# Gated cross-attention block on one core: reordered front, output products inside piece 2, and batch 1's q1 tiles transposed by DMA

**Trace summary.** One profiled execution on the slowest core, in us unless ns is written; L12 is line 12 of the kernel. 1 busy time (PEld: TensorE's weight loads), 2 busy tenths in 40 slices (PEclk: granted clock), 3 DMA queues, 4 the chain that ended last, 5 costly groups with the idle time before them and its releaser, 6 DMA issues.

```text
span 194.1 us, 3047 instructions
## 1 busy us (share of the span) xinstructions
PE 176.0 (91%) x1130; PEld 153.6 (79%) x1130; DVE 113.3 (58%) x281; ACT 83.4 (43%) x124; POOL 73.9 (38%) x89
## 2 busy tenths in 40 slices
PE   0394899999899799999999799999999999999992
PEld 0392444768799799999974359999999999999991
DVE  1676976889769986847894472593512503503303
ACT  2089950485795476595581104320520520500300
POOL 3343002870101395665899689036500500500400
PEclk9999999999999999999999999999999999999999
DMA  6999999499230009020011000000202002002003
GB/s 227 312 396 392 378 407 379 134 370 373 106 107 6 0 24 282 23 108 2 0 51 60 0 0 3 0 0 0 111 0 108 0 3 108 2 0 108 5 0 108
DMA packets 9471, 22.78 MB, mean 117 GB/s; under 512 B 743, under 2 KB 2151, under 8 KB 9456
## 3 DMA queue, kind: packets, MB, share of 16 engines
q1 hardware_dynamic: 9442, 22.58, 31.6%
q10 hardware_dynamic: 14, 0.00, 0.0%
HBM read 18.39 MB, written 4.19 MB: 116 GB/s over the span
## 4 chain that ended last, share of the span: by engine, by line
PE 69%; DVE 10%; POOL 8%; ACT 5%; issue 3%; DMA 2%; ACTq 1%; DVEq 0%; POOLq 0%
PE bank L962 15%; PE bank L964 15%; PE bank L963 15%; PE bank L840 9%; POOL colacc L377 7%; PE bank L950 3%; DMA rt<-in_L_xattn_x_zp_dram 2%; PE bank L922 2%; DVE st L598 2%; PE bank L990 2%; PE bank L898 2%; PE bank L983 2%; PE bank L827 2%; PE bank L985 2%; PE bank L984 1%
## 5 line engine op out<-in xcount | busy, mean ns | idle before, releaser
L962 PE MATMUL bank<-WTh,lnTh 128*128 128x388 f32 (+1 forms) x192 | 67.4, 351 | 0.0
L964 PE MATMUL bank<-WTh,lnTl 128*128 128x388 f32 (+1 forms) x192 | 65.1, 339 | 0.0
L963 PE MATMUL bank<-WTl,lnTh 128*128 128x388 f32 (+1 forms) x192 | 65.0, 338 | 0.0
L394 POOL TENSOR_TENSOR xs<-xs,tb 128x1024 f32<-128x1024 f32 x8 | 19.4, 2422 | 46.1 <-ACT xs L449 46.1
L962 PEld LDWEIGHTS bank<-WTh,lnTh 128*128 128x128 f32 x192 | 36.2, 188 | 0.6 <-DVE lnTl L654 0.2
L963 PEld LDWEIGHTS bank<-WTl,lnTh 128*128 128x128 f32 x192 | 36.2, 189 | 0.0
L964 PEld LDWEIGHTS bank<-WTh,lnTl 128*128 128x128 f32 x192 | 36.2, 189 | 0.0
L840 PE MATMUL bank<-q,q1T 128*128 128x512 bf16 x128 | 30.4, 379 | 1.7 <-ACT q1T L457 1.3
L690 DVE SCALAR_TENSOR_TENSOR xs<-bank,con,xs 128x250 f32<-128x250 f32 (+2 forms) x24 | 12.7, 568 | 20.6 <-PE bank L985 17.1
L840 PEld LDWEIGHTS bank<-q,q1T 128*128 128x128 bf16 x128 | 12.1, 98 | 15.6 <-ACT q1T L457 1.9
L388 POOL TENSOR_TENSOR xs<-xs,colbc 128x512 f32<-128x512 f32 x14 | 18.0, 1313 | 16.7 <-DVE xs L640 11.9
(11 more groups left out here) (98 smaller groups left out, 226.9 us busy)
## 6 DMA issues: line engine op xcount, KB each, us to landing
xs<-in_x_dram SPq DMA_DIRECT2D x8, 512.0 KB, 7.2
landing<-in_ctx_dram SPq DMA_DIRECT2D x8, 512.0 KB, 10.8
ring<-in_ctx_dram SPq DMA_DIRECT2D x8, 512.0 KB, 6.3
out_dram<-xs SPq DMA_DIRECT2D x7, 512.0 KB, 2.6
ring<-in_L_ffn_W_base_dram SPq DMA_DIRECT2D x4, 512.0 KB, 12.3
landing<-in_L_ffn_W_base_dram SPq DMA_DIRECT2D x4, 512.0 KB, 15.5
ring<-in_L_ffn_A_w_dram SPq DMA_DIRECT2D x1, 512.0 KB, 11.6
ring<-in_L_ffn_B_w_dram SPq DMA_DIRECT2D x1, 512.0 KB, 3.9
```

What stands on the lines that cost most here:

```text
L394: nc.gpsimd.tensor_tensor(xs[:, t, :], xs[:, t, :], tb[:, :], ALU.add).then_inc(xb_ready, 1)
L962: mm(o, hi, WTh[:, k, a:b], start=(k == 0), stop=False, skip_group_check=True)
L963: mm(o, hi, WTl[:, k, a:b], start=False, stop=False, skip_group_check=True)
L964: ins = mm(o, lo, WTh[:, k, a:b], start=False, stop=(k == KT - 1), skip_group_check=True)
```

**Old kernel.**

- three runs: 195.85, 196.91, 991.76 us (median 196.91)
- profiled execution, its own time: 195.89 us
- its span: 194.1 us
- busy, share of the span: PE 91%, PE weight load 79%, DVE 58%, ACT 43%, POOL 38%
- granted TensorE clock: full in all 40 slices
- chain that ended last, by engine: PE 69%, DVE 10%, POOL 8%, ACT 5%, issue 3%, DMA 2%
- longest waits of PE: 6.2 us for the first parameters; 1.8 us for q1 rounded by DVE; 1.6 us for the other parameters; 1.3 us for a q1T copy by ACT; 1.1 us for BTl in tile 0; 1.0 us for colacc

**Reference program.**

```python
# x (2, 512, 1024), ctx (2, 1024, 1024), all float32
def fake_quant(x, s, z): return (clip(round(x / s + z), 0, 255) - z) * s
x = x + tanh(g_xattn) * (fake_quant(layernorm(x), x1_scale, x1_zp)      # "q1": 512 x 1024 for each batch
                         @ fake_quant(ctx, x2_scale, x2_zp))            # "q2": 1024 x 1024 for each batch
n = layernorm(x)
base = n @ W_base.T + b_base
gate = softmax(n @ W_gate.T); thr = sigmoid(n @ W_thr + b_thr) * 0.125
w = relu(gate - thr); w = w / sum(w)                                    # 8 experts; a zero sum counts as 1
h = einsum('nd,erd->ner', n, A_w)                                       # rank 16
out = x + tanh(g_ffn) * (base + 2.0 * einsum('ner,ne,eor->no', h, w, B_w))
```

**Modification.** In the front, the copy of the scales out of PSUM goes from VectorE to ScalarE; VectorE takes the LayerNorm moments of tiles 0 and 1 ahead of the reciprocals; the factor 1/scale goes into the coefficients on GpSimd instead of on VectorE; ScalarE makes the q1 tiles earlier in its list; and all four copies to `q1T` are made by VectorE. In the second part, the output products of pieces 0 and 1 are issued in the middle of piece 2 for every tile but tile 0. The four q1 tiles of batch 1 are no longer transposed by TensorE (`flip_q1`) and copied by ScalarE; SyncE's queue issues four DMA transposes from `q1` to `q1T`, behind the stores of tiles 0 and 1. Some context tiles of batch 1 are quantised and rounded one place earlier. The parts of the diff left out below take away `NR1` and the old bank numbers and copy function, add the new semaphores, adjust counts of `coefs`, and change the signature of `combined`.

```diff
...
@@ -271,6 +267,13 @@
                 else:
                     dst, src = source(key)
                     sp.dma_start(dst, src).then_inc(slot_loaded[s], 16)
+
+            def transpose_q1(t):
+                m = t % MT
+                sp.wait_ge(q1_ready, t + 1)
+                if m == 0:
+                    sp.wait_ge(prod_ready, NH * MT)
+                sp.dma_start(q1T[:, :, m * P:(m + 1) * P], q1[:, t % 2, :], transpose=True).then_inc(q1_transposed[m], 16)
 
             for t in range(MT):
                 load_x(t)
@@ -293,6 +296,12 @@
                 if t < T - 1:
                     sp.wait_ge(out_part, NP * (t + 1))
                     sp.dma_start(out[b, m * P:(m + 1) * P, :], xs[:, t, :]).then_inc(s_stored, 16)
+                    if t + 3 == A1_AFTER:
+                        transpose_q1(MT)
+                        transpose_q1(MT + 1)
+                        transpose_q1(MT + 2)
+                    if t + 2 == A1_AFTER:
+                        transpose_q1(MT + 3)
                 else:
                     for i, (_, c, n) in enumerate(outp):
                         sp.wait_ge(out_part, NP * t + i + 1)
@@ -355,11 +364,13 @@
                 ve, y, c, scale, bias = [cf[:, i, t, n:n + 1] for n in range(5)]
                 if i == 0:
                     link(nc.gpsimd.tensor_tensor(y, ve, mhalf[:, :], ALU.pow))
-                    nc.gpsimd.tensor_tensor(scale, y, R1, ALU.mult).then_inc(coefs[i], 1)
-                    nc.gpsimd.tensor_scalar(bias, c, y, Z1, ALU.mult, ALU.add).then_inc(coefs[i], 1)
+                    if t == 0:
+                        pool.wait_ge(s_recip, 1)
+                    link(nc.gpsimd.tensor_tensor(scale, y, R1, ALU.mult))
+                    nc.gpsimd.tensor_scalar(bias, c, scale, Z1, ALU.mult, ALU.add).then_inc(coefs[i], 1)
                 else:
                     link(nc.gpsimd.tensor_tensor(scale, ve, mhalf[:, :], ALU.pow))
-                    nc.gpsimd.tensor_tensor(bias, c, scale, ALU.mult).then_inc(coefs[i], 2)
+                    nc.gpsimd.tensor_tensor(bias, c, scale, ALU.mult).then_inc(coefs[i], 1)
 
             n_add = [0]
 
@@ -393,7 +404,6 @@
                 pool.wait_ge(row_added, t + 1)
                 nc.gpsimd.tensor_tensor(xs[:, t, :], xs[:, t, :], tb[:, :], ALU.add).then_inc(xb_ready, 1)
 
-            pool.wait_ge(s_recip, 1)
             for m in range(MT):
                 ln_coefs(0, m)
             add_columns(0)
...
@@ -492,17 +493,19 @@
                 nc.scalar.activation(gt[:, j, 8:8 + E], g[:, P:P + E], ACT.Exp, bias=gt[:, j, 1:2],
                                      accum_out=gt[:, j, 4:5]).then_inc(exp_ready, 1)
 
+            act.wait_ge(scales_spread, 1)
+            nc.scalar.copy(prm[:, 0:4], bank[1][:, 256:260]).then_inc(scales_copied, 1)
             affine_q1(0)
+            affine_q1(1)
             act.wait_ge(s_recip, 2)
             affine_ctx(0)
-            affine_q1(1)
-            copy_q1T(0)
+            affine_q1(2)
             affine_ctx(1)
-            copy_q1T(1)
-            affine_q1(2)
             affine_q1(3)
             affine_ctx(2)
-            act.wait_ge(s_prm, 2)
+            act.wait_ge(params_spread, 1)
+            nc.scalar.copy(prm[:, 4:7], bank[2][:, 0:3]).then_inc(s_prm, 1)
+            act.wait_ge(s_prm, 1)
             nc.scalar.activation(TGX, GX, ACT.Tanh).then_inc(s_tanh, 1)
             nc.scalar.activation(TGF, GF, ACT.Tanh).then_inc(s_tanh, 1)
             for c in range(3, CPB):
@@ -549,18 +552,14 @@
                     affine_q1(MT + 1)
                     affine_ctx(CPB)
                     affine_ctx(CPB + 1)
+                    affine_ctx(CPB + 2)
                 if t + 2 == A1_AFTER:
                     affine_q1(MT + 2)
                     affine_q1(MT + 3)
-                    copy_q1T(MT)
-                    copy_q1T(MT + 1)
-                    affine_ctx(CPB + 2)
                     affine_ctx(CPB + 3)
+                    affine_ctx(CPB + 4)
                 if t + 1 == A1_AFTER:
-                    affine_ctx(CPB + 4)
                     affine_ctx(CPB + 5)
-                    copy_q1T(MT + 2)
-                    copy_q1T(MT + 3)
                     affine_ctx(CPB + 6)
                     affine_ctx(CPB + 7)
                     scale_columns(1, 0)
@@ -608,11 +607,13 @@
                 mean, var = mv[:, i, t, 0:1], mv[:, i, t, 1:2]
                 link(nc.vector.bn_aggr(mv[:, i, t, :], st[:, t, :, :].rearrange("p a b -> p (a b)")))
                 nc.vector.tensor_scalar(cf[:, i, t, 0:1], var, EPS, None, ALU.add).then_inc(moments[i], 1)
-                nc.vector.tensor_scalar(cf[:, i, t, 2:3], mean, -1.0 if i else NR1, None, ALU.mult).then_inc(moments[i], 1)
+                nc.vector.tensor_scalar(cf[:, i, t, 2:3], mean, -1.0, None, ALU.mult).then_inc(moments[i], 1)
 
             def round_q1(t):
                 dve.wait_ge(q1_affine, t + 1)
-                if t >= 2:
+                if t >= MT + 2:
+                    dve.wait_ge(q1_transposed[t - 2 - MT], 16)
+                elif t >= 2:
                     dve.wait_ge(flipped, flip_no["q1", t - 2] + 1)
                 nc.vector.tensor_scalar(q1[:, t % 2, :], q1u[:, t % 2, :], -CENTRE, None, ALU.add).then_inc(q1_ready, 1)
 
@@ -690,26 +691,20 @@
                     nc.vector.scalar_tensor_tensor(out=part, in0=bank[3 * j + i][:, a:a + n], scalar=TGF, in1=part,
                                                    op0=ALU.mult, op1=ALU.add).then_inc(out_part, 1)
 
-            for h in range(NH):
-                half_stats(0, 0, h)
-            half_stats(0, 1, 0)
-            dve.wait_ge(scales_spread, 1)
-            link(nc.vector.tensor_copy(prm[:, 0:4], bank[1][:, 256:260]))
+            ln_moments(0, 0)
+            ln_moments(0, 1)
+            dve.wait_ge(scales_copied, 1)
             nc.vector.reciprocal(R1, S1).then_inc(s_recip, 1)
-            dve.wait_ge(s_recip, 1)
-            link(nc.vector.tensor_scalar(NR1, R1, -1.0, None, ALU.mult))
-            ln_inputs(0, 0)
             nc.vector.reciprocal(R2, S2).then_inc(s_recip, 1)
-            ln_moments(0, 1, (1,))
+            ln_moments(0, 2)
             round_q1(0)
-            ln_moments(0, 2)
+            ln_moments(0, 3)
             round_q1(1)
+            copy_q1T(0)
             round_ctx(0)
-            dve.wait_ge(params_spread, 1)
-            nc.vector.tensor_copy(prm[:, 4:7], bank[2][:, 0:3]).then_inc(s_prm, 2)
-            ln_moments(0, 3)
+            copy_q1T(1)
+            round_q1(2)
             round_ctx(1)
-            round_q1(2)
             copy_q1T(2)
             round_q1(3)
             round_ctx(2)
@@ -762,14 +757,12 @@
                 if t + 1 < T:
                     split_lo(("ln", t + 1, 0))
                     split_lo(("ln", t + 1, 1))
-                if t + 1 == A1_AFTER:
-                    round_ctx(CPB + 2)
                 split_lo(("hw", t, 0))
                 if t == 0:
                     ln_moments(1, 2)
-                    ln_moments(0, MT)
                     for key in late[12:]:
                         split_lo(key)
+                    ln_moments(0, MT)
                     ln_moments(0, MT + 1)
                     ln_moments(1, 3)
                 if t == A1_AFTER:
@@ -783,9 +776,10 @@
                     round_q1(MT + 1)
                     round_ctx(CPB)
                     round_ctx(CPB + 1)
+                    round_ctx(CPB + 2)
                 if t + 1 == A1_AFTER:
+                    round_q1(MT + 3)
                     round_ctx(CPB + 3)
-                    round_q1(MT + 3)
                     round_ctx(CPB + 4)
                     round_ctx(CPB + 5)
                 finish(t)
@@ -828,7 +822,11 @@
                 ins.then_inc(flipped, 1)
 
             def row_sums(b):
-                pe.wait_ge(q1T_copied, (b + 1) * MT)
+                if b == 0:
+                    pe.wait_ge(q1T_copied, MT)
+                else:
+                    for done in q1_transposed:
+                        pe.wait_ge(done, 16)
                 pb = flip_bank(("rows", b))
                 for m in range(MT):
                     for k in range(KT):
@@ -857,7 +855,7 @@
                     pe.wait_ge(q2_ready, b * NH * CPH + k2 + 1)
                     for m in range(MT):
                         if k2 == 0:
-                            pe.wait_ge(q1T_copied, b * MT + (1 if m == 0 else MT))
+                            pe.wait_ge(q1_transposed[m], 16)
                         if k2 == 0 and m == 3:
                             pe.wait_ge(out_part, NP * (A1_AFTER - 1) + 1)
                         for k in (2 * k2, 2 * k2 + 1):
...
@@ -966,6 +964,8 @@
                         pe.wait_ge(x1_part, NH * MT)
                     if weights and k:
                         flip_weight(weights.pop(0))
+                    if middle and k == KT // 2:
+                        middle()
                 if i == 0:
                     ins.then_inc(g_ready, 1)
 
```

(35 more changed lines are left out.)

**Outcome.** Faster: a run takes 2.3% less time than it did.

The changed kernel takes 191.66 us (median of four runs, 191.60 to 191.73). Against the runs of the kernel before (195.39 to 196.91; the run of 991.76 us stands apart from all others and is left out) the ratio is 0.977, with an interval from 0.975 to 0.980: about 4.4 us faster, or 2.3%.

A forecast was written before the change was run, and what follows sets the result against it. TensorE, busy 91% of the span, was taken to bound the kernel. Gains of 2.3 us (front), 1.5 (batch 1) and 0.2 (end) sum to 4.0, from about 196.3 to 192.3 us, range 190.0 to 197.5.

The forecast's parts named there:

- Front: Start of the kernel: q1 of tile 0 about 1.3 us earlier, last q1T copy at about 19 us, 2.3 us gained.
- Batch 1: Second batch's stage: TensorE loses 32 transposes, about 1.75 us; wait for column sums grows, POOL moves too; net 1.5 us gained.
- DMA transposes: Transposes of the second batch's q1 tiles: estimated 4 us, some 5 us free for the last, so not late.
- the case against it: Last transposes by DMA take about 12 us from issue to landing, holding up the product: 207 us; slower given 0.15.
- End: Output products moved in the last part: TensorE's sum unchanged, first two pieces finished and stored earlier, worth 0.2 us.

**Why the prediction was right, and where its steps missed.**

The forecast was 192.3 us with a range of 190.0 to 197.5, and the kernel took 191.66, 4.4 us less than before by the ratio of 0.977. The main cause of that is the new order of the front. With the front alone the kernel took 193.35 us against 196.19, 2.8 us less, and in the changed kernel's trace the second part of tile 0 begins 3.2 us earlier. Most of the rest is batch 1's transposes leaving TensorE and ACT: with them put back the changed kernel was 1.2 us slower. The 0.4 us that are left are no more than the uncertainty of these comparisons, about 0.5 us.

- Front. The forecast was q1 of tile 0 about 1.3 us earlier, TensorE's two waits of 1.31 and 1.26 us mostly gone, the last copy to q1T at about 19 us, and 2.3 us gained in all. The two waits went as forecast: TensorE's longer waits between 12 and 22 us came to 1.23 us instead of 3.44. But the gain was forecast too small; it was 2.8 us in the run and 3.2 in the changed kernel's trace. The step that failed is the part given to the first coefficients. Rounding of q1's first tile moved from 10.53 to 9.69 us, 0.84 us, and that alone is worth nothing: with only the coefficients made earlier the kernel took 196.37 us against 196.28, because ACT then waited 1.26 us for the first context tile to arrive by DMA, with a ready q1 tile behind it in its list. What counts is the rest of the front: ACT's list puts the second q1 tile into that hole and the others ahead of later context tiles, VectorE takes the moments of tiles 2 and 3 earlier, and it makes all copies to q1T. How the 2.8 us divide among these three was not measured. The last copy starts at 17.93 us in place of 21.15, and tile 0's second part follows 20.4 us behind it in both kernels.
- Batch 1. The forecast was that TensorE loses 1.75 us of work, net 1.5 us. The work did go, but the net was 1.2 us in the run that put it back, and against the kernel before it was 0.9 us if one takes the shifts from tile 0 (3.21 us) to the second column-sum matmul (4.15 us). The wait for POOL's column sums grew from 0.98 to 1.70 us. Only tile 1's transposes lay ahead of POOL's additions, and POOL's work started 0.73 us earlier without them; what tile 2's transposes had cost turned into the longer wait. The forecast saw that wait but had POOL freed of 0.63 us of waiting as well. That failed: POOL got the one context tile at once and then waited 1.23 us for the next, which DVE rounded only after the last q1 tile. From tile 2's bias addition to its last column-sum addition POOL took 18.48 us instead of 18.69, 0.21 us less and not 0.63. These 0.73 and 0.21 us are the 0.9. That POOL is the limit there is shown by leaving out its last two additions: the wait vanished, and the kernel was 1.7 us faster by the ratios.
- One part of the gain from batch 1 was not foreseen: with the transposes back on TensorE, the copies of the transposed tiles stood in ACT's list ahead of context tiles, waited 4.18 us for TensorE, and then POOL stood still 0.63 us for a context tile behind them. The DMA transposes take the copies off ACT, too. In the traces this is 0.40 of 1.35 us: POOL's work from tile 2's bias addition on took 18.88 us with the transposes back on TensorE and 18.48 without. The other 0.95 us are tile 1's transposes.
- DMA transposes. The forecast gave each 4 us, naming no source for the figure, with some 5 us free for the last; the case against it was one of 12 us. One took 3.1 us from issue to landing, and no wait for one shows in the trace. The last was issued at 90.97 us and landed at about 94.1, 0.3 us ahead of the product's first weight load at 94.42. Its tile is used only by the product's seventh matmul, so the margin was about 1.6 us, an estimate from the product's matmuls, 0.22 us apart. The Trainium skill, in "DMA: Bandwidth & Descriptors", rules for kernel authors, says that a transpose beside ordinary DMAs needs no precaution, while transposes from different queues have to be serialised. Here all four are issued by SyncE's one queue, with a store between them, so the trace agrees with the first half and no run here shows the second.
- End. The forecast was that the output products leave TensorE's sum unchanged and 0.2 us are gained. The end did get shorter by 0.25 us (3.74 against 3.99 us from the last output product on with these products at the end of the piece), but TensorE took 0.2 us more from tile 0 to there. Net by the traces 0.05 us; the timing (192.24 us with them at the end, 0.4 us slower by the ratios, with an interval that reaches 0) does not settle it.
- Not in the forecast: TensorE's wait of 1.08 us for the last weight split in tile 0 disappeared, and one of 1.08 us appeared in tile 1, so that this part of the change gave nothing. With the splits put back behind the moments the kernel took 191.60 us, and the 1.08 us in tile 1 were gone and 1.05 us in tile 0 back.

That the total came out within 0.7 us owes something to luck, errors of opposite sign: the front gave 0.5 us or more above its forecast, batch 1 0.3 to 0.6 us and the end about 0.15 us below theirs.

**What to carry to other kernels.**

An engine that works through a list stands still at the first item whose data has not arrived; before you make an early item faster, look at what the engine does next, and see whether ready work can stand in the hole there. Work taken off the busiest engine counts only up to the next engine that ends the same stage, here POOL's additions, and a wait that disappears in one tile should be looked for in the next. Follow a removed copy through the list that it stood in: what was queued behind it may count too, here 0.40 us beside 0.95.

**What the runs showed of the hardware.**

A DMA transpose of a 128 x 1024 bf16 tile within SBUF cost 1.28 us to issue and landed 3.1 us after its issue; the four raised the packets of the whole execution from 9,471 to 13,694, about 1,060 each.

In the changed kernel GpSimd's additions of 128 x 512 fp16 tiles to `colacc` take 1.15 to 1.17 us in most places, and 1.42 to 1.67 us where they start beside VectorE's roundings of 8-bit tiles to bf16. The roundings are longer there as well: the one that starts at 89.45 us, 0.2 us behind an addition, takes 1.49 us, and 0.69 in the front. The Trainium skill, "SBUF — State Buffer", section "SBUF: two separate sides", says that the two engines share one pair of ports as an exclusive lock, held for a whole instruction, when VectorE runs an instruction in a mode with two ports or with two inputs in SBUF. The longer additions and roundings agree with that; that the rounding is such an instruction, no run here shows.

TensorE's start varies by half a microsecond from run to run. In the six traces of kernels with the whole new front (the one with the front alone among them), tile 0's first transposes begin at 38.21, 38.31, 38.55, 38.70, 38.71 and 38.76 us, though the lists up to there are the same; the changed kernel's own trace is the second. Its 3.2 us of gain at tile 0 thus hold some 0.4 us that the run with the front alone (38.71) does not have. Granted clock reads 1.00 in every stretch, but the fillers of 128 columns come one each 0.105 us from 8.53 us on in the changed kernel (32 in 3.37 us), the pace of 1.2 GHz, and one each 0.057 us from 12.51 us on, that of 2.4 GHz; with the output products at the end they still come each 0.107 us at 12.85 us. TensorE had been busy with fillers since 8.5 or 8.6 us in both. The Trainium skill, "TensorE: Matmul & The Clock Gate", section "Wait — 56ns, not 53.3ns?", gives 106.7 ns and 55.6 ns from start to start for such matmuls at the two clocks, and the trace agrees within 2.5%. Differences of 0.4 us between kernels with the same front should therefore not be explained from their lists.
